# A mixer kernel with a shorter router, x's halves turned by DMA transposes, and half of the sum over mixers made by accumulating DMAs

**Trace summary.** The page is one execution under the profiler, slowest core; times in us unless marked ns, Lnnn a source line. Parts: engine busy times, 40 slices in busy tenths (PEclk is TensorE's granted clock), DMA queues, the critical chain, the costliest instruction groups (busy, mean ns, idle before and its releaser), DMA issues. The chain is left out here.

```text
span 721.5 us, 11016 instructions
## 1 busy us (share of the span) xinstructions
PE 646.9 (90%) x3577; PEld 344.3 (48%) x3577; DVE 601.3 (83%) x1177; ACT 461.2 (64%) x803; POOL 60.6 (8%) x67
## 2 busy tenths in 40 slices
PE   3799999899998999899998999899998999898623
PEld 2346464445643564445644555445644564444411
DVE  7588877898889988899789987898789987889876
ACT  3565746976477665976477765976477765756403
POOL 2010001100010001200010000200010001001101
PEclk9898999999999999999999999999999999999955
DMA  8550106000800035000710026000720024000012
GB/s 224 131 174 1 59 2 234 0 12 2 284 9 11 1 120 177 0 12 1 258 36 11 1 99 197 1 12 1 228 65 12 1 75 162 11 1 1 0 55 73
DMA packets 40614, 49.69 MB, mean 69 GB/s; under 512 B 6470, under 2 KB 36458, under 8 KB 40554
## 3 DMA queue, kind: packets, MB, share of 16 engines
q1 hardware_dynamic: 40556, 48.96, 21.6%
HBM read 38.85 MB, written 8.52 MB: 66 GB/s over the span
## 5 line engine op out<-in xcount | busy, mean ns | idle before, releaser
L1256 PE MATMUL ps_main<-xh,w_hi 128*128 128x512 f16 x768 | 294.3, 383 | 8.2 <-ACT decay_s L514 5.6
L1256 PE MATMUL ps_main<-xh,w_lo 128*128 128x512 f16 x768 | 293.9, 383 | 0.0
L1256 PE MATMUL ps_main<-xl,w_hi 128*128 128x512 f16 x768 | 293.5, 382 | 0.0
L811 DVE TENSOR_TENSOR_SCAN hid<-decay_s,hid 128x1024 f32<-128x1024 f32 (+1 forms) x64 | 138.2, 2159 | 7.7 <-DVE hid L829 1.4
L514 ACT ACTIVATE hid<-ps_main,vecs 128x512 f32<-128x512 f32 x128 | 88.3, 690 | 84.0 <-PE ps_main L1256 83.5
L514 ACT ACTIVATE decay_s<-ps_main,vecs 128x512 f32<-128x512 f32 x128 | 88.2, 689 | 60.7 <-PE ps_main L1256 59.7
L1256 PEld LDWEIGHTS ps_main<-xh,w_hi 128*128 128x128 f16 x768 | 76.4, 100 | 100.3 <-ACT decay_s L514 12.7
L1256 PEld LDWEIGHTS ps_main<-xl,w_hi 128*128 128x128 f16 x768 | 75.8, 99 | 92.6 <-issue 3.5
L1256 PEld LDWEIGHTS ps_main<-xh,w_lo 128*128 128x128 f16 x768 | 75.7, 99 | 84.2 <-issue 2.4
L514 ACT ACTIVATE gate_s<-ps_main,vecs 128x512 f32<-128x512 f32 x128 | 88.0, 687 | 33.1 <-PE ps_main L1256 32.3
L829 DVE TENSOR_TENSOR hid<-gate_s,hid 128x1024 f32<-128x1024 f32 (+1 forms) x72 | 79.4, 1102 | 8.1 <-ACT hid L514 6.7
(11 more groups left out here) (139 smaller groups left out, 562.6 us busy)
## 6 DMA issues: line engine op xcount, KB each, us to landing
comb_all<-comb_dram SPq DMA_DIRECT2D x32, 512.0 KB, 4.9
x_in<-in_L_attn_x SPq DMA_DIRECT2D x16, 512.0 KB, 7.2
resid<-in_L_attn_x SPq DMA_DIRECT2D x8, 1024.0 KB, 6.3
out<-resid SPq DMA_DIRECT2D x7, 1024.0 KB, 5.4
expert<-experts SPq DMA_DIRECT2D x8, 192.5 KB, 2.1
w_stage<-in_L_attn_Wg SPq DMA_DIRECT2D x4, 256.0 KB, 3.3
w_stage<-in_L_attn_Wd SPq DMA_DIRECT2D x4, 256.0 KB, 4.4
w_stage<-in_L_attn_Wv SPq DMA_DIRECT2D x4, 256.0 KB, 4.9
```

Of the source, the lines that this page charges most:

```text
L811: dve.tensor_tensor_scan(states(pc), staged(decay_s, pc, pc.c), states(pc), start, ALU.mult, ALU.add).then_inc(scanned, 1)
L1256: ins = pe.matmul(ps_main[:, i % BANKS], w[:, 3 * m + kind, k, half * P:(half + 1) * P], v[:, bt.par, k, chunk(c)], start=(n == 0), stop=( ...
```

**Timings so far.**

- median of 3 runs: 724.13 us (721.62 to 726.49)
- profiled execution, its own time: 723.24 us
- its span: 721.5 us
- TensorE (PE) busy: 646.9 us (90%), 3577 matmuls
- VectorE (DVE) busy: 601.3 us (83%)
- ScalarE (ACT) busy: 461.2 us (64%)
- GpSimd (POOL) busy: 60.6 us (8%)
- granted TensorE clock, mean: 0.963
- DMA: a row of mixer weights (comb_all, 512 KB), issue to landing: 4.9 us
- DMA: half a batch of x (x_in, 512 KB), issue to landing: 7.2 us
- DMA: one expert (192.5 KB), issue to landing: 2.1 us
- DMA engines: 49.69 MB, mean 69 GB/s

**Task.**

```python
# first half, on x1 = ln(x)
logits = x1 @ gate_W                          # two of four mixers are chosen
comb = one_hot(top2(logits)) * softmax(...)   # a weight for each token and mixer
g, v, d = x1 @ Wg[m] + bg, x1 @ Wv[m] + bv, x1 @ Wd[m] + bd
h[m] = scan along the sequence of (0.001 + 0.998 * sigmoid(d)) * h + sigmoid(g) * tanh(v)
x = x + ln(sum over m of comb[m] * h[m])
# second half, on u = ln(x); one expert for each batch of 1024 tokens in the kernel's terms
z = ln(u) * ln_g + ln_b
z_bn = (mean(z over the sequence) - bn_mean) * rsqrt(bn_var + EPS) * bn_g + bn_b
probs = softmax(z_bn @ Wr + br);  idx = argmax(probs);  gate = probs[idx]
y = relu(z @ W_down[idx] + b_down) @ W_up[idx] + b_up
x = x + ln(y * gate)
```

**Patch.**

- **Router.** The mean over the sequence is no longer formed on VectorE: `Wr` is scaled once (`wr_mul`), and four matmuls multiply it by the sums of u, broadcast; what is constant is added once to `br_all`. The index is taken from the logits' maximum, no longer from the probabilities, and the gate from the sum of the exponentials. VectorE's linked chain falls from 14 links to 6.
- **x.** From the second batch on, x is normed in place, its halves are made as token rows (`x_rows`, in the space of `normed`), and two DMA transposes of 512 KB each, issued from SyncE, turn them into `xh` and `xl`, whose layout is now (tile, half, 128). The first batch still goes through TensorE.
- **Sum over mixers.** GpSimd issues four DMAs for each batch that add plane p to plane p + 2 (p = 0 to 3) in SBUF, 512 KB each; TensorE then turns planes 4 to 7 alone.
- **Orders.** Many steps of the three engines' orders, of the start and of the last batch stand at other places.

```diff
+            def move_x(nx):
+                for a, split, moved in ((0, x_split_hi, xh_moved), (1, x_split_lo, xl_moved)):
+                    sp.wait_ge(split, done(nx) - C)
+                    sp.sem_inc(split_seen, 1)
+                    sp.dma_start_transpose(out=(xh, xl)[a][:, nx.par].rearrange("p t k j -> p (t k) j"),
+                                           in_=x_rows[:, a].rearrange("p t d -> p (t d)")).then_inc(moved, 16)
...
             def run(bt, nx, pv):     # SyncE
                 load_next_x(bt, nx)
                 load_resid(bt)
                 load_expert(pv)
+                move_x(nx)
                 load_weights(bt, nx)
                 store(pv)
...
+            def add_plane(bt, p, c=None):     # GpSimd
+
+                pool.wait_ge(weighed, PLANES * bt.n + PLANES * (c or 0) + p + 3)
+                if p >= KT:
+                    pool.wait_ge(plane_added[p - KT], 16 * (bt.n + (c or 0)) + 16)
+                pool.sem_inc(add_go, 1)
+                pool.dma_start(hid[:, p + KT, tokens(c)], hid[:, p, tokens(c)], accum_op=ALU.add
+                               ).then_inc(plane_added[p], 16)
...
             def run(bt, nx, pv):
                 power("a", a_root_in, a_root, pv)
                 power("t", t_root_in, t_root, pv)
                 power("x", x_root_in, x_root, nx)
+                add_plane(bt, 0)
+                add_plane(bt, 1)
+                add_plane(bt, 2)
+                add_plane(bt, 3)
                 power("y", y_root_in, y_root, pv)
...
+            def high_rows_x(nx, c):     # ScalarE
+
+                act.wait_ge(x_normed, done(nx, c))
+                act.activation(x_rows[:, 0, span(c)], x_in[:, span(c)], ACT.Copy).then_inc(x_split_hi, 1)
...
+            def low_rows_x(nx, c=None):     # VectorE
+                for cc in chunks(c):
+                    dve.wait_ge(x_split_hi, done(nx, cc) - C)
+                    dve.tensor_tensor(x_rows[:, 1, span(cc)], x_in[:, span(cc)], x_rows[:, 0, span(cc)],
+                                      ALU.subtract).then_inc(x_split_lo, 1)
...
             def run(bt, nx, pv):     # VectorE
                 pcs = pieces(bt)
                 a_moments(pv)
-                residual(pv)
                 multiply(bt, pcs[0])
                 scan(bt, pcs[0])
                 weigh(bt, pcs[0])
+                residual(pv)
                 t_moments(pv)
...
-                route_in(pv)
+                low_u(pv)
                 route_logits(pv)
-                route_pick(pv)
-                low_u(pv)
                 multiply(bt, pcs[3])
                 scan(bt, pcs[3])
+                route_pick(pv)
                 weigh(bt, pcs[3])
+                low_rows_x(nx)
                 join_h(pv, 0)
                 join_h(pv, 1)
                 multiply(bt, pcs[4])
                 scan(bt, pcs[4])
                 weigh(bt, pcs[4])
-                low_x(nx)
                 low_h(pv)
...
             def turn_plane(pv, p, c=None):     # TensorE
                 m, k = divmod(p, KT)
                 pe.wait_ge(weighed, PLANES * pv.n + PLANES * (c or 0) + p + 1)
+                if p < 6:
+                    pe.wait_ge(plane_added[p - KT], 16 * (pv.n + (c or 0)) + 16)
...
             def route(pv):
-                pe.wait_ge(z_ready, pv.n + 1)
-                pe.matmul(ps_route, ones[:], z_wr[:, 1], start=True, stop=True).then_inc(route_done, 1)
+                pe.wait_ge(wr_ready, KT)
+                pe.wait_ge(uh_ready, KT * C * (pv.n + 1))
+                for k in range(KT):
+                    for c in range(C):
+                        ins = pe.matmul(ps_route, u_sums[:, k, c:c + 1].broadcast_to([P, P]), wr_mul[:, k],
+                                        start=(k == 0 and c == 0), stop=(k == KT - 1 and c == C - 1))
+                ins.then_inc(route_done, 1)
...
             def run(bt, nx, pv):
                 for i, bank in enumerate(banks(bt)):
-                    if i == 2:
-                        turn_planes(pv, (0, 1, 2, 3, 4, 5, 6, 7))
+                    if i == 4:
+                        turn_planes(pv, (4, 5, 6, 7))
                     if i == 22:
                         turn_u(pv)
-                    if i == 25:
+                    if i == 26:
                         route(pv)
-                    if i == 31:
+                    if i == 29:
                         down(pv)
-                    if i == 32:
-                        pe.wait_ge(h_ready, done(pv))
-                        turn_x(nx)
-                    if i == 39:
-                        pe.wait_ge(xl_ready, KT * C * (nx.n + 1))
-                        up(pv)
                     if i == 40:
+                        up(pv)
                         gates(nx)
-                    if i == 45:
-                        turn_weights(nx)
                     product(bt, i, bank, False)
+                turn_weights(nx)
```

More of the change, by code:

```diff
@@ L61, in mixer_kernel @@
     EVAC = PLANES * 3 * C
+    TURNED = (4, 5, 6, 7)
     CONSTS = 2 + M + E + 3 * M - 2
@@ L189, in mixer_kernel @@
         weighed = sem("weighed")
+        plane_added = [sem(f"plane_added{p}") for p in range(4)]
+        add_go = sem("add_go")
         x_loaded = [sem(f"x_loaded{c}") for c in range(C)]
@@ L337, in _, with load_vecs, load_gate_weights @@
             sp.sem_inc(out_stored, 17)
+            def load_vecs():
+                row = 0
+                for v in (bg, bv, bd):
+                    sp.dma_start(vec_rows[row:row + PLANES, :], v.rearrange("m (k p) -> (m k) p", p=P)
+                                 ).then_inc(vecs_loaded, 16)
+                    row += PLANES
+                for v in (ln_g, ln_b, bn_g, bn_b, bn_mean, bn_var):
+                    sp.dma_start(vec_rows[row:row + KT, :], v.rearrange("(k p) -> k p", p=P)
+                                 ).then_inc(vecs_loaded, 16)
+                    row += KT
+                for a in range(2):
+                    sp.dma_start(vec_rows[row:row + E, a * H:(a + 1) * H], b_down).then_inc(vecs_loaded, 16)
+            def load_gate_weights():
+                sp.dma_start(gw_stage[:], gate_W.rearrange("(k p) m -> p k m", p=P)).then_inc(gw_loaded, 16)
             load_x_chunk(first, 0)
             load_matrix(0, GATE)
-            load_x_chunk(first, 1)
             load_matrix(0, DECAY)
             load_matrix(0, VALUE)
[L343 to L354, removed]
+            load_x_chunk(first, 1)
+            load_vecs()
+            load_gate_weights()
             load_mixer(1)
@@ L375, in _, with load_next_x @@
                 load_comb(first, m)
-            def load_next_x(bt, nx):
-                sp.wait_ge(x_normed, done(bt))
+            def move_x(nx):
[4 more added lines that the diff above has]
+                                           in_=x_rows[:, a].rearrange("p t d -> p (t d)")).then_inc(moved, 16)
+            def load_next_x(bt, nx, first=False):
+                if first:
+                    sp.wait_ge(x_normed, done(bt))
+                else:
+                    sp.wait_ge(x_split_lo, done(bt) - C)
                 for c in range(C):
@@ L460, in last @@
                 power("t", t_root_in, t_root, pv)
+                add_plane(bt, 0, 0)
+                add_plane(bt, 1, 0)
+                add_plane(bt, 2, 0)
+                add_plane(bt, 3, 0)
                 power("y", y_root_in, y_root, pv)
+                add_plane(bt, 0, 1)
                 power("a", a_root_in, a_root, bt, 0)
+                add_plane(bt, 1, 1)
                 power("t", t_root_in, t_root, bt, 0)
+                add_plane(bt, 2, 1)
+                add_plane(bt, 3, 1)
                 power("a", a_root_in, a_root, bt, 1)
@@ L507, in evacuate @@
                 if kind == VALUE and fresh and not first and (pc.c or 0) == 0:
-                    act.wait_ge(plane_turned, PLANES * (bt.n - 1) + pc.plane + 1)
+                    if pc.plane in TURNED:
+                        act.wait_ge(plane_turned, len(TURNED) * (bt.n - 1) + TURNED.index(pc.plane) + 1)
+                    else:
+                        act.wait_ge(plane_added[pc.plane], 16 * bt.n)
                 if kind == VALUE:
@@ L512, in evacuate @@
                     dst = staged(gate_s if kind == GATE else decay_s, pc, c)
+                if first and i == 0:
+                    act.wait_ge(vecs_ready, 1)
                 act.wait_ge(main_filled, EVAC * bt.n + i + 1)
@@ L547, in _, with high_gate_weights, normalise @@
             act.activation(share[:, 0, 0:1], ones[:, 0:1], ACT.Sigmoid)
[L548 to L555, removed]
+            def high_gate_weights():
+                act.wait_ge(gw_loaded, 16)
+                act.activation(gw[:, :, 0], gw_stage[:], ACT.Copy, scale=W_SCALE).then_inc(gw_hi_ready, 1)
+            def normalise(key, rows, ts, ready, count, out=normed):
                 for t in ts:
-                    ins = act.activation(normed[:, t], rows[:, t], ACT.Identity, bias=shift[key][:, t:t + 1],
```

(84 more changed lines are left out.)

156 lines of the change are left out of this document (70 added, 86 removed).

**Forecast.** TensorE was taken to set the loop's time until VectorE is full. Gains of together about 54 us, including perhaps 2 us at the start, less 12 us given back: 724 - 54 + 12 = 682 us, range 666 to 706 us.

**Effect.** New time over old: 0.957, so faster.

The changed kernel takes 692.29 us (median of 9 runs, 691.3 to 694.27), the kernel before 723.23 us beside it: a ratio of 0.957, 95% interval 0.956 to 0.959, or 30.9 us less. The profiled execution took 695.97 us, with a span of 694.2 us: 3.7 us above the median, so what its trace shows of the gain is 27.3 us and not 30.9.

A forecast was written before the change was run, and what follows sets the result against it.

The forecast's parts named there:

- 28 us for the planes: Loop, TensorE: half of the 64 plane transposes leave its queue, 3.5 us in each of 8 batches.
- 12 us for x: Loop, TensorE: the 16 transposes of x leave its queue, 1.75 us in each of 7 batches.
- 9 us for the router in the loop: TensorE's 13.4 us wait for the router's input nearly vanishes: 11 us, less 2 us for extra matmuls.
- 3 us in the tail: Tail: the shorter router chain brings the expert about 3 us earlier, inside a 6.0 us wait.
- 12 us given back: Loop: VectorE, busy 71 of 78 us, makes TensorE wait now and then, 1.5 us a batch.
- twice a plain load: DMAs: at twice a plain load's 4.9 to 7.2 us, four adds and two transposes still fit beside a batch.
- way to the other side: Loop: slow DMA transposes bring the low half late, TensorE waits 8 us or more in 7 batches: about 735 us.

The follow-up runs named there:

- three of the new orders: Kernel before with adding DMAs, residual after plane 0, last five y tiles scaled after bank 47, planes turned at bank 4: 709.63 us; without the DMAs 740.66 us.

**Why the prediction was right, and what in it was not.**

The kernel became 30.9 us faster (723.23 to 692.29 us), because the change takes about 5 us of transposes out of TensorE's queue in each batch and, with its orders, shortens VectorE's chain as well. Both had filled the period of 82 us; it is now 76.8 us. The number that shows the first: with all planes turned on TensorE again, the changed kernel took 717.3 us, 25.0 us more (late turning included, since all eight were turned at bank 4, and not at bank 2 as before). That the orders are needed too is shown by the adding DMAs alone in the kernel before, which took 722.5 us, 1.2 us less than it, and by the same DMAs with three of the new orders, which took 709.6 us. These three orders without the DMAs took 740.7 us, some 7 us of that loss together with a lower granted clock. What each of the other orders is worth was not tried.

- **What bounds the loop.** The prediction said that TensorE sets the time, busy 81 to 82 of 85 us, and that what leaves its queue comes off the time until VectorE is full. The direction was right, but the limit was misjudged. VectorE was full already: of 82.1 us it was busy 70.9, waited about 9 for ScalarE, GpSimd and others, and only 0.9 of that for TensorE's turned planes. Read as busy time it seemed to have 11 us to spare. A chain of dependent steps has no such room. The adding DMAs alone show it: they won 1.2 us of the 28 forecast for them, and where TensorE lost no clock 1.1 us in a period instead of 3.5. The prediction priced no order in the loop, so that its sum for a batch came out all the same is in part luck.
- **28 us for the planes, 12 us for x, 9 us for the router in the loop and 3 us in the tail.** Undone one by one in the changed kernel (the router with the places of its steps) they cost 25.0, 9.9 and 13.0 us. The sizes held, each on top of the others. The sum, 47.9 us, is more than the 30.9 us of the whole change: parts undone one by one need not add up. The likely reason is that the new orders fit the new parts and cost time without them, as three of them did alone in the kernel before (17.3 us, the clock's part included). The changed kernel with all three parts undone was not run, so it stays open.
- **12 us given back, 1.5 us a batch.** In an undisturbed batch of the loop this came out: 3.5 + 1.75 + 1.3 - 1.5 = 5.05 us forecast, 82.1 - 76.8 = 5.3 us measured. TensorE is busy 5.2 us less and waits 3.5 us, before 3.8; the new waits are for ScalarE (1.0 us for u's normed rows, 1.1 and 1.0 us for banks). VectorE lost 1.9 us of work, where the prediction had some 2.
- **The tail.** The step that failed is the one that gave the last batch its share of the transposes and 3 us for an earlier expert. For the stretch from the last batch's turning to the end, the prediction's terms come to 8 to 10 us of gain (7 for the planes of two batches, 1.3 for one wait of the router, 3 for the expert, less 1.5 to 3 given back). By the two traces it became 2.7 us longer: 2.2 us longer up to the last turned plane, about 0.6 us shorter from the last transposes of u to the expert's first matmul, and 1.1 us longer from there to the end.

Up to the last turned plane the end hangs on VectorE, which was busy 9.2 to 9.6 us of every 10 in the 30 us before it already in the kernel before, so transposes taken from TensorE win nothing there. VectorE weighs the last plane 1.3 us later than before (its waits up to there grew from about 10 to 13 us, with one of 3.6 us for the router's sigmoids on ScalarE), and the last transposes end 1.6 us behind it, no longer 0.7. Of these the chain of waits shows this:

```profile
646.96 3.52 DMA hid<-hid
...
650.61 2.78 PE ps_aux L1346 x12
```

The last add is issued at 646.96 us and lands before VectorE has weighed the last plane (651.8 us), as the prediction wanted, but TensorE can turn the last three planes of this half only from 650.6 us; in the kernel before, 28 of the 32 transposes of this half were done before VectorE had weighed the last plane. And these 12 transposes take 0.23 us each, where those 28 took 3.22 us, 0.115 us each: the mean granted clock of this stretch of 10 us was 0.76, before it was 1.00. After that, the index of the expert comes 5.7 us after the last transposes of u begin, no longer 7.2 us, so only 1.5 us earlier (the router's matmuls at half clock take 1.86 us, before 0.61 us), and the matmul that needs the expert comes 9.9 us after them, no longer 10.5: 0.6 us won, not 3. It now waits 5.2 us for the low half of u, because VectorE first finishes the previous batch:

```profile
669.19 2.76 DVE resid L994 x8
671.95 1.21 DVE u_split L929 x2
...
673.30 1.88 PE ps_aux L1382 x4
```

With the old router put back, VectorE did these 2.76 us while TensorE turned u and ScalarE took its high half (671.5 to 674.2 us, before the router's chain), and the low half was ready before the expert had landed. That whole last stretch was 1.1 us shorter than in the changed kernel. Moving the 2.76 us alone was not tried, so what it would give is open, and so is the cause of the last 1.1 us.
- **The DMAs.** The prediction had no row for adds and transposes and took twice a plain load as safe. (Its way to the other side, 8 us in each of 7 batches, comes by its own terms to 682 + 56 = 738 us, not 735.) Adds land in 4.9 us, as the plain loads of the mixer weights did before; the transposes land in 6.9 and 7.9 us. TensorE waited for an add only once (2.2 us) and for `xl` once (1.3 us). The feared case, a late low half in each batch, did not come. Other DMAs landed later, half a batch of x after 10.0 us, no longer 7.2, but VectorE's waits for x did not grow (3.3 us before, 2.0 after). The page "DMA: Bandwidth & Descriptors" of the Trainium skill gives 261 GB/s for a DMA transpose with a middle dimension that isn't contiguous and about 350 to 400 GB/s for the contiguous case (section "Latency and other measured facts"); for 512 KB that would be an estimate of 2.0 us, or of 1.3 to 1.5 us. The traces have more than three times that from issue to landing, and the measurement decides.
- **682 us against 692.3.** The prediction took 42 us off and 30.9 came. The difference is about that of the tail, 8 to 10 us of gain forecast and 2.7 us of loss found. The profiled execution has besides one period of 80.2 us, 3.4 us above the others, in which the mean granted clock fell to 0.98; it took 3.7 us more than the median, so this period may be its own. The time lay inside the range of 666 to 706 us.

**What to carry to other kernels.**

An engine that is busy 86% of a period can still be as binding as one at 96%: add its waits for engines other than the first one and the gaps between its short linked steps to its busy time, and if that makes the period, expect little from taking work off the first engine alone. Here that work was worth 1 us alone. With three orders changed the same DMAs made 31 us of difference, but those orders alone had cost 17 us, so both together won 14. A part that shows no gain when tried alone should be tried again with the order of what waits for it, and the granted clock of each period looked at first, since it moved some of these results by 7 us and more. A step that comes late in a loop, where others run beside it, can become the end's critical step: look at the last iteration by itself.

**What the runs showed of the hardware.**

- A stretch of half clock can eat a gain. With the adding DMAs alone, products came 0.43 us apart, for 3 us, after a wait of 1.7 us for the router; the kernel before waited longer at that place, 2.1 us, and kept the full clock there.

```profile
387.00:389.00 2.00, 2.00 (x11) 0.90 (x10) 1.38 (x9) 1.28 (x4) 0.00 (x0) 1.00 0.00 0
```

This row is of the kernel before, at the same place in its batch. What tips it the traces don't say. DMA traffic at the same moment (a share of 1.03 in the half-clock window, none here) is not enough for it: the changed kernel kept the full clock from 380 to 386 us at a DMA share of 1.11.
- GpSimd's power of 128x8 took 1.64 us where VectorE stood still for it, and 2.53 us in the changed kernel, where VectorE's multiply had begun 0.2 us before it and a scan followed:

```profile
341.17 1.23 DVE L902 TENSOR_TENSOR hid<-gate_s,hid 128x1024 f32<-128x1024 f32 x1
341.36 2.53 POOL L464 TENSOR_TENSOR root_a<-root_in_a,neg_half 128x8 f32<-128x8 f32 x1 [18.97 <-DVE root_in_a L792]
```

The Trainium skill, "GPSIMD Engine Reference", section 1, says that GpSimd shares its SBUF interfaces with VectorE and that VectorE's instructions with two SBUF inputs contend; these two durations agree with it. It isn't the whole of it: in the kernel before the same power took 1.64 us beside the same multiply where GpSimd began first:

```profile
375.52 1.64 POOL L437 TENSOR_TENSOR root_x<-root_in_x,neg_half 128x8 f32<-128x8 f32 x1 [4.07 <-DVE root_in_x L726]
375.67 1.23 DVE L829 TENSOR_TENSOR hid<-gate_s,hid 128x1024 f32<-128x1024 f32 x1 [0.29 <-issue]
```

There VectorE's multiply started 0.29 us late instead. Of the six such powers in the kernel before's six periods three took 1.64 and three 2.52 us. DMA traffic isn't the cause: one took 1.64 us at a DMA share of 1.02 (VectorE idle), one 2.52 us at 0.00 (VectorE multiplying).
- An accumulating DMA in SBUF issued by GpSimd holds GpSimd for 0.88 us and lands 512 KB in 4.9 us. The adds are 31.8 us of the 40.3 by which GpSimd's busy time rose (60.6 to 100.9 us), and cost VectorE nothing that can be seen: its scan of 128x1024 took 2.29 us either way.
